# Masked, row-normalised adjacency product in float32: label tiles on 128 partitions, another order and chunking of the columns, and last rows shared by two engines

## The diff under test

- Labels: y transposed is laid out on the host as tiles of 512 columns, eight tiles of 16 classes on top of each other on 128 partitions and three more beside them. Two loads replace one. The weights of the label matmul are made on VectorE from an iota, one 128 x 128 tile for each of the eight, with the class number in the rows of its own tile and zero elsewhere.
- Columns: the groups keep their sizes of 15, 15 and 10 blocks but start at blocks 25, 0 and 15, so the narrow last block of 8 columns is in the first group (1880 columns) and the last group has 10 whole blocks (1280 columns).
- Chunks: the last group is read in 12 chunks of three row blocks and three of one; the other groups keep chunks of two. GpSimd finds the negatives in all of the last group but its two last blocks; ScalarE had every fourth chunk of it.
- Between groups ScalarE scales its rows before its first check, and VectorE after the first block instead of the second.
- Last rows: the sums of the last group are closed and inverted in one piece, VectorE finishes rows 6 to 9 and 0 to 2, ScalarE scales rows 3 to 5 and GpSimd adds their base. Rows 6 to 9 are stored first.
- One of the splits of h on GpSimd comes a chunk later, and the base is made in another order of blocks.

```diff
+GROUP = [15, 15, 10]
+FIRST = [25, 0, 15]
+LABEL_TILE = 512
+
+
+def columns_of(g, n, p):
+    return FIRST[g] * p, min(n, (FIRST[g] + GROUP[g]) * p)
+
+
+def label_tiles_of(n, p):
+    ends = [columns_of(g, n, p) for g in range(len(GROUP))]
+    return [(g, i - at, min(LABEL_TILE, end - i)) for g, (at, end) in enumerate(ends) for i in range(at, end, LABEL_TILE)]
...
-    CHUNKS = (NB + 1) // 2
+
+    ROWS = [[tuple(range(b, min(b + 2, NB))) for b in range(0, NB, 2)] for _ in range(NG - 1)]
+    ROWS.append([tuple(range(b, b + 3)) for b in range(0, NB - 3, 3)] + [(b,) for b in range(NB - 3, NB)])
...
+    SPLIT_AT = (-1, -1, 3, 5, 9)
...
+    ON_ACT = range(3, 6)
+    STORES = [(6, GROUP[-1]), (0, 6)]
+    BASE_ORDER = (2, 3, 0, 1)
...
-    def blocks_of(c):
-        return list(range(2 * c, min(2 * c + 2, NB)))
-
     def sign_on_act(g, c):
-        return c == CHUNKS - 1 or (g == NG - 1 and c % 4 == 3)
-
-    every = [(g, c) for g in range(NG) for c in range(CHUNKS)]
+        return NB - 1 in ROWS[g][c] or (g == NG - 1 and NB - 2 in ROWS[g][c])
+
+    every = [(g, c) for g in range(NG) for c in range(len(ROWS[g]))]
     place = {gc: q for q, gc in enumerate(every)}
+    home = {(g, b): (place[g, c], s) for g, c in every for s, b in enumerate(ROWS[g][c])}
...
+        def by_blocks(row, q):
+            g, c = every[q]
+            nb, w = len(ROWS[g][c]), WIDTH[g]
+            return row[:, 0:nb * w].rearrange("p (b i) -> p b i", i=w)
+
+        def a_of(q):
+            return by_blocks(a_ring[:, q % SLOTS, :, :].rearrange("p b i -> p (b i)"), q)
...
-        yt_sb = m_ring[0:C, :, :].rearrange("c s i -> c (s i)")[:, 0:2 * N]
+        yt_sb = neg[:, 0, :, :].rearrange("p b i -> p (b i)")[:, 0:4 * LABEL_TILE]
+
+        class_w = h_full[:, 0, :, :].rearrange("p b f -> p (b f)").bitcast(BF16)[:, 0:YT * P].rearrange(
+            "p (t i) -> p t i", i=P)
...
-            sp.dma_start(yt_sb.bitcast(F32), y_t[:, :]).then_inc(yt_loaded, 16)
+
+            sp.dma_start(yt_sb[:, 0:2 * LABEL_TILE].bitcast(F32), y_tiles[:, 0:LABEL_TILE]).then_inc(yt_loaded[0], 16)
             load_x(0)
+            sp.dma_start(yt_sb[0:over, 2 * LABEL_TILE:4 * LABEL_TILE].bitcast(F32), y_tiles[0:over, LABEL_TILE:],
+                         ).then_inc(yt_loaded[1], 16)
...
+            def store_last(n):
+                first, end = STORES[n]
                 b = FIRST[NG - 1]
-                sp.wait_ge(rows_ready, end)
+                sp.wait_ge(rows_ready, sum(k not in ON_ACT for at in STORES[:n + 1] for k in range(*at)))
+                if ON_ACT[0] in range(first, end):
+                    sp.wait_ge(out_ready, NG)
                 sp.dma_start(out[:, b + first:b + end, :], out_sb[:, first:end, :]).then_inc(out_stored, 16)
...
-            nc.gpsimd.iota(class_col[:, :], pattern=[[0, 1]], base=1, channel_multiplier=1).then_inc(pool_step, 1)
-            pool.wait_ge(pool_step, 1)
-            nc.gpsimd.tensor_copy(class_w[:, :], class_col[:, 0:1].to_broadcast([C, P])).then_inc(class_w_ready, 1)
+            nc.gpsimd.iota(class_of[:, :], pattern=[[-C, YT]], base=1, channel_multiplier=1).then_inc(pool_step, 1)
...
+            pool.wait_ge(last_scaled, len(ON_ACT))
+            pool.wait_ge(base_ready, B // PART)
+            ks = slice(ON_ACT[0], ON_ACT[-1] + 1)
+            bs = slice(FIRST[NG - 1] + ks.start, FIRST[NG - 1] + ks.stop)
+            nc.gpsimd.tensor_tensor(out_sb[:, ks, :], out_sb[:, ks, :], x_sb[:, bs, :], ALU.add).then_inc(out_ready, 1)
...
+            def scale_last_rows():
+                act.wait_ge(group_stored, 16 * (NG - 1))
+                act.wait_ge(recip_ready, NG)
+                for k in ON_ACT:
+                    nc.scalar.activation(out_sb[:, k, :], acc(k, 0, F), ACT.Copy, scale=recip[:, k:k + 1],
+                                         ).then_inc(last_scaled, 1)
...
+                if g > 0 and c == 0:
+                    scale_rows(g - 1)
...
-                if g > 0 and c == 0:
-                    scale_rows(g - 1)
+                if (g, c) == every[-1]:
+                    scale_last_rows()
...
-            pe.wait_ge(yt_loaded, 16)
             pe.wait_ge(class_w_ready, 1)
             for k, (g, i, w) in enumerate(label_tiles):
                 if k >= LABEL_BANK:
                     pe.wait_ge(labels_narrow, k - LABEL_BANK + 1)
-                i0 = FIRST[g] * P + i
-                nc.tensor.matmul(ps[:, k % LABEL_BANK, 0:w], class_w[:, :], yt_sb[:, 2 * i0 + 1:2 * (i0 + w):2],
+                if k % YT == 0:
+                    pe.wait_ge(yt_loaded[k // YT], 16)
+                rows = slice(0, P if k < YT else over)
+                at = 2 * LABEL_TILE * (k // YT)
+                nc.tensor.matmul(ps[:, k % LABEL_BANK, 0:w], class_w[rows, k % YT, :], yt_sb[rows, at + 1:at + 2 * w:2],
                                  start=True, stop=True).then_inc(labels_spread, 1)
...
-                    m = m_ring[:, at % MR, k * P:(k + 1) * P]
-                    nc.tensor.matmul(acc(k, 0, W1), m, h_sb[:, b, 0:W1], start=(b == 0 and k % PER_BANK == 0),
+                    w = min(P, WIDTH[g] - k * P)
+                    m = m_ring[:, at % MR, k * P:k * P + w]
+                    nc.tensor.matmul(acc(k, 0, W1)[0:w], m, h_sb[:, b, 0:W1], start=(b == 0 and k % PER_BANK == 0),
                                      stop=False, skip_group_check=True)
-                    mm = nc.tensor.matmul(acc(k, 0, F), m, h_sb[:, b, W1:W], start=False, stop=(b == NB - 1),
+                    mm = nc.tensor.matmul(acc(k, 0, F)[0:w], m, h_sb[:, b, W1:W], start=False, stop=(b == NB - 1),
...
+            def make_class_weights():
+                dve.wait_ge(pool_step, 1)
+                wait_own(nc.vector.tensor_scalar(class_pos[:, :], class_of[:, :], 0.0, None, ALU.max))
+                wait_own(nc.vector.scalar_tensor_tensor(class_one[:, :], class_pos[:, :], float(C), class_pos[:, :],
+                                                        ALU.is_le, ALU.mult))
+                nc.vector.tensor_copy(class_w[:, :, :], class_one[:, :].rearrange("p (t o) -> p t o", o=1).to_broadcast(
+                    [P, YT, P])).then_inc(class_w_ready, 1)
...
-            def finish_sums(n, first, end):
-                dve.wait_ge(sums_closed, n + 1)
-                if first == 0:
-                    nc.vector.tensor_copy(bad[:, SIGN_BAD + n:SIGN_BAD + n + 1], ps[:, 0, SIGN_COL:SIGN_COL + 1])
-                bank, whole, over = first // PER_BANK, end // PER_BANK, end % PER_BANK
-                totals = ps[:, bank:whole, F:F + (PER_BANK - 1) * W1 + 1:W1]
+            def finish_sums(g):
+                nb = GROUP[g]
+                dve.wait_ge(sums_closed, g + 1 if g < NG - 1 else NG - 1 + len(PIECES))
...
-            def finish_rows(g, n, first, end):
-                dve.wait_ge(recip_ready, n + 1)
-                for k in range(first, end):
+            def finish_last_rows():
+                g = NG - 1
+                dve.wait_ge(recip_ready, NG)
+                for k in (k for at in STORES for k in range(*at) if k not in ON_ACT):
                     nc.vector.scalar_tensor_tensor(out_sb[:, k, :], acc(k, 0, F), recip[:, k:k + 1],
                                                    x_sb[:, FIRST[g] + k, :], ALU.mult, ALU.add).then_inc(rows_ready, 1)
...
+                        if g > 0 and b == 0:
+                            finish_sums(g - 1)
+                            scale_rows(g - 1)
...
-                    if g > 0 and c == 0:
-                        finish_sums(g - 1, 0, GROUP[g - 1])
-                        scale_rows(g - 1)
...
-            for n, (first, end) in enumerate(PIECES):
-                finish_sums(NG - 1 + n, first, end)
-                finish_rows(NG - 1, NG - 1 + n, first, end)
+            finish_sums(NG - 1)
+            finish_last_rows()
...
+    y_tiles = np.zeros((p, 2 * LABEL_TILE), y.dtype)
+    classes = y.shape[1]
+    for k, (g, i, w) in enumerate(label_tiles_of(n, p)):
+        at = FIRST[g] * p + i
+        row, half = k % (p // classes) * classes, k // (p // classes) * LABEL_TILE
+        y_tiles[row:row + classes, half:half + w] = y[at:at + w].T
```

More of the change, by code:

```diff
@@ L20, in build_masked_adjacency @@
     PER_BANK = 3
-    GROUP = [15, 15, 10]
     NG = len(GROUP)
-    FIRST = [sum(GROUP[:g]) for g in range(NG)]
-    WIDTH = [min(N, (FIRST[g] + GROUP[g]) * P) - FIRST[g] * P for g in range(NG)]
+    WIDTH = [end - at for at, end in (columns_of(g, N, P) for g in range(NG))]
     GW = max(WIDTH)
@@ L47, in build_masked_adjacency @@
     ALPHA, EPS_L1, EPS_LN = 0.1, 1e-12, 1e-5
-    LAB_N = 512
+    YT = P // C
     RK = 500
@@ L51, in build_masked_adjacency, with bases_for @@
     BIG = 3.0e38
-    def blocks_of(c):
-        return list(range(2 * c, min(2 * c + 2, NB)))
     def sign_on_act(g, c):
-        return c == CHUNKS - 1 or (g == NG - 1 and c % 4 == 3)
-    every = [(g, c) for g in range(NG) for c in range(CHUNKS)]
```

(85 more changed lines are left out.)

23 lines of the change are left out of this document (10 added, 13 removed).

## The program it belongs to

```python
h = jnp.maximum(_layernorm(x, axis=-1), 0.0)
adj = A * (y @ y.T)
row_l1 = jnp.maximum(jnp.sum(jnp.abs(adj), axis=1, keepdims=True), 1e-12)
adj = adj / row_l1
out = x + 0.9 * (adj @ h) + 0.1 * h0
```

## Baseline

| what | value |
|---|---|
| time, median of 3 | 283.6 us (283.23 to 284.54) |
| the profiled execution | 284.37 us, span 282.6 us |
| TensorE | busy 240.2 us (85%) |
| VectorE | busy 248.4 us (88%) |
| ScalarE | busy 218.9 us (77%) |
| GpSimd | busy 212.1 us (75%) |
| moved by DMA | 109.28 MB, mean 387 GB/s |
| chain of waits that ended last | DMA 38%, GpSimd 19%, TensorE 16%, VectorE 14%, issue 9% |

### Profiler output for the unedited kernel

The page is one execution under the profiler, slowest core; times in us unless marked ns, Lnnn a source line. Parts: engine busy times, 40 slices in busy tenths (PEclk is TensorE's granted clock), DMA queues, the critical chain, the costliest instruction groups (busy, mean ns, idle before and its releaser), DMA issues.

```text
span 282.6 us, 10226 instructions
## 1 busy us (share of the span) xinstructions
PE 240.2 (85%) x4653; PEld 231.8 (82%) x4653; DVE 248.4 (88%) x241; ACT 218.9 (77%) x211; POOL 212.1 (75%) x105
## 2 busy tenths in 40 slices
PE   2454898977989998979898699999979799999991
PEld 0154898967989998979898699989979799999891
DVE  0999999998998799899866699999699999898985
ACT  3694899999885668789555578777589999898980
POOL 7098479999999766499999999977586397546440
PEclk9998699999999997999999979999979999999997
DMA  7999999999999999999999999999999999999912
GB/s 184 428 401 402 423 417 414 422 421 349 417 419 417 417 419 415 421 415 421 416 421 418 419 419 419 418 417 418 418 402 355 378 382 356 417 416 414 410 44 93
DMA packets 18106, 109.28 MB, mean 387 GB/s; under 512 B 1304, under 2 KB 1384, under 8 KB 18048
## 3 DMA queue, kind: packets, MB, share of 16 engines
q1 hardware_dynamic: 17072, 103.93, 91.3%
q10 hardware_dynamic: 576, 2.62, 2.3%
q0 software_dynamic: 416, 2.09, 1.8%
HBM read 105.89 MB, written 2.62 MB: 384 GB/s over the span
## 4 chain that ended last, share of the span: by engine, by line
DMA 38%; POOL 19%; PE 16%; DVE 14%; issue 9%; ACT 2%; SPq 0%; POOLq 0%; DVEq 0%; ACTq 0%
DMA a_ring<-adj_t 36%; POOL neg L317 14%; DVE m_ring L609 8%; PE ps L461 7%; PE ps L463 6%; POOL out_sb L325 3%; DVE stats L577 3%; PE ps L495 2%; DMA x_sb<-x 2%; ACT h_full L364 1%; DVE out_sb L654 1%; ACT junk L400 1%; DVE ps L604 1%; POOL rem_same L303 1%; ACT out_sb L391 1%
## 5 line engine op out<-in xcount | busy, mean ns | idle before, releaser
L609 DVE SCALAR_TENSOR_TENSOR m_ring<-ps,label_col,a_ring 128x1920 bf16<-128x1920 uint8 (+2 forms) x118 | 221.4, 1934 | 21.6 <-DMA a_ring<-adj_t 19.6
L461 PE MATMUL ps<-h_sb,m_ring 128*128 128x129 f16 x1560 | 196.5, 224 | 20.2 <-DVE m_ring L609 11.0
L400 ACT ACTIVATE junk<-a_ring 128x3840 uint8<-128x3840 uint16 (+3 forms) x60 | 174.5, 2916 | 43.9 <-DMA a_ring<-adj_t 43.7
L463 PE MATMUL ps<-h_sb,m_ring 128*128 128x128 f16 x1560 | 196.3, 226 | 0.0
L317 POOL TENSOR_SCALAR neg<-a_ring 128x3840 bf16<-128x3840 f32 (+1 forms) x53 | 160.0, 3031 | 45.1 <-DMA a_ring<-adj_t 44.9
L461 PEld LDWEIGHTS ps<-h_sb,m_ring 128*128 128x128 bf16 x1560 | 156.4, 101 | 23.6 <-DVE m_ring L609 13.1
L463 PEld LDWEIGHTS ps<-h_sb,m_ring 128*128 128x128 bf16 x1560 | 154.8, 99 | 0.1
L495 PE MATMUL ps<-h_sb,neg 128*128 128x1 f16 x1440 | 43.5, 163 | 8.9 <-POOL neg L317 8.8
L495 PEld LDWEIGHTS ps<-h_sb,neg 128*128 128x128 bf16 x1440 | 41.3, 96 | 10.3 <-POOL neg L317 10.3
L376 ACT ACTIVATE h_full<-x_sb,shift,rstd 128x128 f32<-128x128 f32 x40 | 15.8, 479 | 0.2 <-DVE shift L598 0.2
L409 ACT ACTIVATE junk<-a_ring 128x2320 uint8<-128x2320 f32 (+2 forms) x7 | 13.3, 1906 | 0.0
(11 more groups left out here) (68 smaller groups left out, 61.6 us busy)
## 6 DMA issues: line engine op xcount, KB each, us to landing
a_ring<-adj_t SPq DMA_DIRECT2D x38, 1920.0 KB, 18.4
a_ring<-adj_t SPq DMA_DIRECT2D x19, 1160.0 KB, 11.0
x_sb<-x SPq DMA_DIRECT2D x4, 640.0 KB, 16.4
h_full<-h ACTq DMA_DIRECT2D x4, 640.0 KB, 9.2
a_ring<-adj_t SPq DMA_DIRECT2D x2, 960.0 KB, 18.0
result<-out_sb POOLq DMA_DIRECT2D x2, 960.0 KB, 10.9
a_ring<-adj_t SPq DMA_DIRECT2D x1, 580.0 KB, 10.0
result<-out_sb SPq DMA_DIRECT2D x1, 384.0 KB, 2.3
```

The lines of the kernel that those rows point to most:

```text
L400: nc.scalar.activation(junk[k % 2][:, 0:nb * w].rearrange("p (b i) -> p b i", i=w), a_u16[:, q % SLOTS, 0:nb, 0:2 * w:2], ACT.Copy, accum_ ...
L461: nc.tensor.matmul(acc(k, 0, W1), m, h_sb[:, b, 0:W1], start=(b == 0 and k % PER_BANK == 0), stop=False, skip_group_check=True)
L463: mm = nc.tensor.matmul(acc(k, 0, F), m, h_sb[:, b, W1:W], start=False, stop=(b == NB - 1), skip_group_check=True)
L609: nc.vector.scalar_tensor_tensor(m_ring[:, at % MR, i:i + w], label_row[g][:, i:i + w], label_col[:, b:b + 1], a_ring[:, q % SLOTS, b % 2, ...
```

## Expected

The prediction took the stream of adjacency loads, about 415 GB/s with DMA engines always busy, as the bound. It summed 283.6 - 1.8 (start) - 2.7 (move to last group) + 0.5 (tail) = 279.6 us, between 277.0 and 282.3.

## Timing with the edit

New time over old: 1.0124, so slower.

The changed kernel takes 287.31 us (286.93 to 287.61, 4 runs) where the kernel before takes 283.59 us beside it (283.23 to 284.54): a ratio of 1.0124, 95% interval 1.0110 to 1.0138, so it is slower by 1.2%; the two medians are 3.7 us apart. The profiled execution took 287.35 us, with a span of 285.5 us (before 282.6).

A forecast was written before the change was run, and what follows sets the result against it.

The forecast's parts named there:

- The premise, that TensorE has room in every stretch: Where the change acts, adjacency loads at about 415 GB/s bound the kernel and no compute engine is full.
- The rival on the slower side, 284.5 us: Larger chunks hold slots longer, ScalarE's checks delay the last flag by 4 us or more, no gain at move; slower: 0.05.
- The start, 1.8 us: From 2 to 6 us, label rows on 16 partitions lose 2.5 us; tiles on 128 partitions win back 1.8 us.
- The turn to the last group, 2.7 us: From 210 to 240 us, 368 GB/s loses 3.4 us; fuller slots and VectorE's earlier sums win back 2.7 us.
- Both lie on the path, because the stream never rests: Gains of 1.8 us at the start and 2.7 us at the last group's move both shorten the total time.
- The tail, 0.5 us longer: After the last landing, VectorE finishes about 0.9 us later, shared rows return 3 x 0.27 us, single close costs some: +0.5 us.
- The 1.30 us for a mask of 1160 columns: In the tail, VectorE's masks of 1160 columns cost 1.30 us each in a row of twelve, so 1280 columns cost 1.44.

## Looking back

### Why the prediction was wrong

It forecast 279.6 us, faster; the kernel took 287.3 us against 283.6, slower by 1.2%.

The main cause: the change moves the narrow last block, 8 columns, into the first group of columns and lets TensorE take it as 8 columns instead of a padded 128. Each change between a 128-column and an 8-column weight load costs TensorE 0.09 us (starts 0.15 us apart instead of 0.06), eight times in a chunk, so that a chunk takes it 4.91 us where it took 4.20, while the DMA engines bring one in 4.44. The backlog meets the new order at the turn to the second group, where ScalarE and VectorE wait for the closed sums earlier than before; VectorE stands for 11 us, one load waits 20.3 us for its slot, and the stream loses 5.5 us. With the piece padded to 128 columns again and nothing else undone the kernel took 283.58 us, with 72 columns 283.89, and with the narrow piece kept but the old order at the turn 283.73: each takes away 3.4 to 3.7 us, the whole loss. Without the backlog the order at the turn is worth 0.1 us. The granted clock is not the cause: it was 0.960 to 0.976 in the runs of the changed kernel and 0.953 to 0.976 with the piece padded.

- **The premise, that TensorE has room in every stretch.** This step failed. The prediction read "no compute engine is full" from busy shares and priced only loads, VectorE and ScalarE. In the first group of the kernel before, TensorE needed 4.20 us of every 4.74 us of stream (a chunk of 1920 KB at 415 GB/s), and the change both shortened the chunk to 4.44 us and lengthened TensorE's part to 4.91. The narrowed slices stood in the diff and had no term in the sum. Nor had the new order at the first turn: the prediction counted VectorE's taking its sums after one block as a gain, and only at the turn to the last group.
- **The rival on the slower side, 284.5 us.** The prediction's way to a slower kernel was another one, ScalarE's checks at the very end, late by 4 us or more. In the trace VectorE waits 0.32 us for ScalarE's last check. The price was not worked out right either: 279.6 with 4 us more and the 2.7 us at the move not gained is 286.3 us, not 284.5. That it lies near the measured 287.3 is luck, for the mechanism was not this one.
- **The start, 1.8 us.** Right in kind, half in size. The rate from 2 to 6 us rose from 160 to 317 GB/s, and at 10 us the stream was 0.38 MB ahead, 0.9 us. It was not more because the prediction looked at 2 to 6 us alone: in the 2 us before, the changed kernel moved 11 GB/s and the kernel before 120, which takes 0.22 MB of the gain back. The labels themselves started later than before, at 7.05 instead of 5.57 us, because the first step of the label weights on VectorE, 8 columns wide, was held until 6.07 us by GpSimd's zeros of `m_rem`, while the first label tiles had landed at 3.7 us. The Trainium skill, "SBUF — State Buffer", in "SBUF: two separate sides", calls the port pair that VectorE and GpSimd share an exclusive lock, held for a whole instruction, when VectorE runs in a mode of two ports, or has two inputs there while GpSimd reads. The trace agrees with the blocking, but no run shows which mode the step, which has one input, was in; and with two more stretches of zeros in front (the piece padded) the step lasted from 1.10 to 7.34 us, across three instructions of GpSimd and not one. The head start is not worth its length at the end either. With the piece padded the stream was 0.34 MB ahead of the kernel before at 64 us and 0.07 MB at 68: the rate in between was 238 GB/s against 306, in a dip where loads wait for GpSimd and which the prediction, with 415 GB/s read from 6 to 60 us, left out. With the zeros written in half the time the lead was kept, 0.44 MB at 120 us, and the kernel took 283.68 us, no less than 283.58.
- **The turn to the last group, 2.7 us.** This step failed as well. The rate rose as forecast, from 368 to 413 GB/s, but the time did not follow: with the piece padded and the last group read in chunks of two row blocks again instead of three (triples), and ScalarE on its signs as before, the rate was 387 GB/s and the kernel took 283.22 us, against 283.58 with triples. "Both lie on the path, because the stream never rests" is what fails. The mean rate over 16 DMA engines is not what sets the end: with triples half of the engines ran dry about 4 us before the other half, a share of 0.50 and 203 GB/s from 264 to 268 us. With the piece padded the stream was 1.4 MB ahead of the kernel before at 260 us (106.2 against 104.8 MB), which is 3.3 us of mean rate, but its last landing was only 1.9 us earlier. And even that did not set the end: once the last triple had landed, at 265.1 us, VectorE had 8.97 us of masks to do without a pause. What keeps half of the engines behind stays open, and so does what made the stretch from 210 to 240 us slow before. Idle engines are the smaller part of it: the share was 0.98 against 1.02, 4% less, where the rate was 11% less.
- **The tail, 0.5 us longer.** Right in kind, near in size. From the last landing to the end of the last mask it was 2.8 us before and 4.1 us in the changed kernel, and from there to the end of the span 8.1 and 7.7 us: 0.8 us longer. The 1.30 us for a mask of 1160 columns was misread: the row of twelve is ten whole blocks and one in two pieces, with short waits for loads between, and the starts inside a pair are 1.34 us apart. For 1280 columns they are 1.46 us apart, near the 1.44 of the sum.

The ledger of the changed kernel against the one before, in spans: the last landing 2.1 us later, masks behind it 1.3 us longer, the finish 0.4 us shorter, which is the difference of the spans, 3.0 us.

### What to carry to other kernels

Price each engine by its time for one chunk against the time of the chunk's load, group by group, and not by its busy share: an engine at 4.2 of 4.7 us has no room for eight small extra costs a chunk. A ragged piece of a few columns is cheaper padded to the full tile than taken at its own width amid full tiles, unless it can be grouped so that the width seldom changes. And before a dip in the mean DMA rate is counted as time to win, look at how the stream ends: if some engines run dry early, the mean is not the bound, and a larger last chunk may give back in compute what it gains in landing.

### What the runs showed of the hardware

- A change of the weights' width between 128 and 8 columns set the next matmul's start 0.09 us later, both ways; 72 columns amid 128 did not (0.06 us apart as ever). The loads of 8 columns themselves were no slower: 82 to 85 ns against 96 to 98. Those of 72 columns took 110 to 114 ns, and the matmuls lost nothing by it.
- A VectorE instruction on 128 x 8 elements lasted 4.97 us while GpSimd wrote zeros, and ended 0.03 us behind them; with half as many elements to write it lasted 3.56 us. GpSimd's zeros went by the number of elements: 5000 bf16 in 4.34 us, 2500 float32, the same bytes, in 2.25.
- In the last microseconds of the stream half of the DMA engines were idle while the other half still moved data, in the kernels that read the last group in chunks of three (with the piece padded, a share of 0.50 for 4 us and 8 packets in flight instead of 16). In the kernel before, the share at 264 to 268 us was still 1.02.
